# The output stage's stores issued by GpSimd instead of SyncE, and four gathers under way instead of eight

## What was changed

The step `stores` moves from SyncE's program to GpSimd's, with a lag of 12 rounds instead of 10 and behind the gathers of the round. The stores count on four semaphores (`scatter`) that before belonged to the gathers, so the gathers have four semaphores left, and gather t waits for the landing of gather t - 4 instead of t - 8.

```diff
-                got = gather + scatter
+                got, stored = gather, scatter
...
-                    def stores(t):
-                        sp.wait_ge(*done("out_lo", t + 1))
-                        sp.dma_start(out[t * P:(t + 1) * P, :], res[:, t % UNROLL]).then_inc(store[t % UNROLL].handle, 16)
-                    staggered(N_TILES, [(0, load_left), (3, load_rest), (10, stores)])
-                    for s in range(UNROLL):
-                        sp.wait_ge(store[s].handle, store[s].after(16 * N_TILES // UNROLL))
+                    staggered(N_TILES, [(0, load_left), (3, load_rest)])
...
-                    staggered(N_TILES, [(0, gathers)])
+                    def stores(t):
+                        pool.wait_ge(*done("out_lo", t + 1))
+                        pool.dma_start(out[t * P:(t + 1) * P, :], res[:, t % UNROLL]).then_inc(stored[t % UNROLL].handle, 16)
+                    staggered(N_TILES, [(0, gathers), (12, stores)])
+                    for s in range(UNROLL):
+                        pool.wait_ge(stored[s].handle, stored[s].after(16 * N_TILES // UNROLL))
...
-                            dve.wait_ge(*landed(store, t - UNROLL))
+                            dve.wait_ge(*landed(stored, t - UNROLL))
```

## The computation

```python
x_l = (h @ W_l).reshape(n, H, C)              # H = 8 heads of C = 64
x_r = (h @ W_r).reshape(n, H, C)
m = leaky_relu(x_l[src] + x_r[dst], negative_slope=0.2)
alpha = einsum('ehc,hc->eh', m, att)          # src, dst: the edges and one self edge per node
ea = exp(alpha - segment_max(alpha, dst)[dst])
w = ea / maximum(segment_sum(ea, dst)[dst], 1e-16)
out = segment_sum(w[:, :, None] * x_l[src], dst).reshape(n, H * C) + bias
x = elu(out) + x
```

## Where the time went without the edit

| what | value |
| --- | --- |
| median of three runs | 4466.59 us |
| the profiled execution's own time | 4469.37 us |
| its span in the profile | 4467.3 us |
| busy TensorE matmul / VectorE / ScalarE / GpSimd | 3984.2 / 2938.3 / 2409.0 / 2478.2 us |
| DMA, hardware queue / software queue | 645.06 MB / 316.38 MB |
| the last stage's gathers | 80, first issued at 4209.0 us, last at 4421.0 us |

### Its profile

One profiled execution on the slowest core, in us unless ns is written; L12 is line 12 of the kernel. 1 busy time (PEld: TensorE's weight loads), 2 busy tenths in 40 slices (PEclk: granted clock), 3 DMA queues, 4 the chain that ended last, 5 costly groups with the idle time before them and its releaser, 6 DMA issues. The chain is left out here.

```text
span 4467.3 us, 64987 instructions
## 1 busy us (share of the span) xinstructions
PE 3984.2 (89%) x18443; PEld 1932.5 (43%) x18443; DVE 2938.3 (66%) x4935; ACT 2409.0 (54%) x5748; POOL 2478.2 (55%) x2401
## 2 busy tenths in 40 slices
PE   4699999999999999989867589999899979999698
PEld 3244444554445544444411144444355538666232
DVE  8565677446775457767655577677677756777577
ACT  0155566555663346657766666566444433555499
POOL 0000677765770047755477633477688857777232
PEclk6599999999999999999965699999999995998799
DMA  0398676876767766679754489666555547888698
GB/s 5 117 318 295 212 203 201 175 173 199 204 199 234 261 222 201 196 238 304 260 145 135 132 286 300 235 204 196 182 189 189 188 152 205 279 273 267 207 357 308
DMA packets 492100, 965.58 MB, mean 216 GB/s; under 512 B 98638, under 2 KB 101070, under 8 KB 491747
## 3 DMA queue, kind: packets, MB, share of 16 engines
q1 hardware_dynamic: 358772, 645.06, 44.2%
q0 software_dynamic: 132976, 316.38, 24.9%
HBM read 706.13 MB, written 358.38 MB: 238 GB/s over the span
## 5 line engine op out<-in xcount | busy, mean ns | idle before, releaser
L597 PE MATMUL psum<-w_out,ring 128*128 128x512 f16 x5760 | 1332.1, 381 | 69.7 <-DVE ring L1009 65.8
L1208 POOL DMA_INDIRECT ring<-Z,index_d x837 | 839.5, 1003 | 605.6 <-DMA Z<-ring 317.6
L597 PE MATMUL psum<-w_own,room 128*128 128x512 f16 x3840 | 995.7, 381 | 23.6 <-DMA room<-HT 21.3
L1281 DVE SCALAR_TENSOR_TENSOR acc<-psum,inverse_d,acc 128x512 f32 x956 | 718.0, 751 | 354.5 <-PE psum L1227 218.0
L597 PEld LDWEIGHTS psum<-w_out,ring 128*128 128x128 f16 x5760 | 549.7, 98 | 687.1 <-DVE ring L1009 103.0
L1246 ACT ACTIVATE sel_ring<-square,ones 128x128 f16<-128x128 f16 x1195 | 480.0, 402 | 585.8 <-PE psum L1227 583.2
L878 ACT ACTIVATE ring<-psum 128x512 f16<-128x512 f32 x480 | 286.4, 597 | 826.9 <-PE psum L778 813.8
L597 PEld LDWEIGHTS psum<-w_own,room 128*128 128x128 f16 x3840 | 373.6, 98 | 493.6 <-DMA room<-HT 47.5
L1226 PE MATMUL psum<-ring,sel_ring 128*128 128x512 f16 x1076 | 428.6, 398 | 92.4 <-issue 41.3
L1227 PE MATMUL psum<-ring,sel_ring 128*128 128x512 f16 x1076 | 432.6, 402 | 0.0
L1239 ACT ACTIVATE square<-lane_row,minus_d 128x128 f16<-128x128 f32 x956 | 383.6, 402 | 30.2
(11 more groups left out here) (267 smaller groups left out, 6157.9 us busy)
## 6 DMA issues: line engine op xcount, KB each, us to landing
Z<-ring SPq DMA_DIRECT2D x400, 256.0 KB, 4.1
HT<-ring SPq DMA_DIRECT2D x320, 256.0 KB, 3.8
room<-HT SPq DMA_DIRECT2D x320, 256.0 KB
AGG_A<-sums SPq DMA_DIRECT2D x160, 264.0 KB, 4.0
acc<-in_L_gnn_bs SPq DMA_DIRECT2D x160, 256.0 KB, 4.7
X<-acc SPq DMA_DIRECT2D x160, 256.0 KB, 4.0
room<-X SPq DMA_DIRECT2D x160, 256.0 KB, 3.3
acc<-in_x SPq DMA_DIRECT2D x80, 256.0 KB, 5.5
```

The lines of the kernel that those rows point to most:

```text
L597: ins = nc.tensor.matmul(bank_[:], left[:, a, k, :], w[:, b, k, :], start=(k, a, b) == PARTS[0], stop=(k, a, b) == PARTS[-1])
L1208: pool.indirect_dma_start(out=step_rows(st, i), out_offset=None, in_=Z, in_offset=bass.IndirectOffsetOnAxis(ap=st.order["index"][:, i:i + ...
L1281: dve.scalar_tensor_tensor(its, banks[i % 4][:], st.order["inverse"][:, bass.ds(t, 1)], its, ALU.mult, ALU.add)\
```

## A guess before measuring

ScalarE was taken to bound the last stage at 11.7 us per four tiles; a 3.4 us VectorE stall makes 12.6, over some 17 groups 15 us, with queue and lead 17 us: 4484 us, between 4463 and 4508.

## On the chip

The kernel needs nearly the same time, 0.38% more.

The changed kernel takes 4481.57 us, the median of ten runs (4475.69 to 4491.68); the kernel before took 4464.41 us (4459.22 to 4473.47) beside it. The ratio is 1.0038, with a 95% interval of 1.0028 to 1.0047: slower by 17 us.

What follows compares the result with a forecast made beforehand.

Steps and rivals of the forecast that it cites:

- ScalarE bounds the stage: Last stage: ScalarE is busy all 50 us of each steady window, VectorE 39; four tiles take 11.7 us.
- taking the stores off SyncE gains nothing: Last stage: SyncE's stores bound nothing, so moving them off SyncE gains nothing by itself.
- Four gathers instead of eight don't bind: Last stage: four gathers in 11.7 us leave more time than any gather's 7.7 us to landing.
- VectorE has 4.4 us of work between the finish and the reading: VectorE, from a finish's end to reading the gather: 5.25 us, or 4.4 us without 0.84 us waiting for ScalarE.
- The gather needs 7.8 us from there: GpSimd, after the finish: store issue 1.0 us, gather issue 1.0 us and 5.8 us to landing, 7.8 us together.
- VectorE stalls 3.4 us in each group: Last stage: VectorE's 9.2 us plus 3.4 us make four tiles 12.6 us; some 17 of 20 groups, 15 us.
- A few more for the queue: Gather queue: a store's packets ahead of the gather's may add some to the 15 us; no separate size given.
- a few less for VectorE's lead: Last stage: VectorE's lead on ScalarE takes off a few us; the total was put at 17 us.
- The strongest way to the other side: Gathers land in 3.6 us, VectorE needs 10.4 us per four tiles, time stays 4467 us; "the same" had chance 0.30.

## Review

### Why the prediction was right

The prediction was 4484 us, slower by 17 us, and the kernel became slower by 17 us (4464.41 to 4481.57). The main cause is the order on GpSimd: the store of tile t-12 stands ahead of gather t+1 and waits for VectorE's finish (`res`) of that tile, so that gather leaves only two rounds before VectorE reads it, and VectorE stands still for 2.9 us in each group of four tiles that it reads at once. With that store four rounds later and everything else as in the change, the kernel took 4467.32 us, no more than before within 0.15%; with it one round earlier, 4527.29 us. In the traces, the last stage from VectorE's first weighing of gathered rows (`far`) to the end of the span, is 260.4 us long after and 244.4 us before. Of these 16.0 us, 13.5 lie ahead of the start of VectorE's last finish; they come with the order, since with the stores four rounds later that stretch was no longer than before (238.7 us, 241.2 before). The other 2.5 us lie behind it and are not the order's: they come with stores that GpSimd issues.

Point by point:

- *ScalarE bounds the stage, and taking the stores off SyncE gains nothing.* Right. ScalarE was busy for all 50 us of a steady window before, and is so again, with the stores on GpSimd, once they stand four rounds later. The Trainium skill says on its page "Trainium Kernel Development and Optimization", under "Key Constraints", that DMAs issued from different engines run on the same 16 DMA engines, and that issuing from several saves the sequencer's issue time only. The trace agrees: the DMA share of that kernel is 1.00 to 1.01 in a steady window, 1.01 to 1.02 before the change.
- *Four gathers instead of eight don't bind.* Right: with four gathers as the only change, the kernel took 1.0003 times the time of before.
- *VectorE has 4.4 us of work between the finish and the reading.* Right: 4.62 us in the group of the trace after that VectorE begins to read at 4343.44 us, 0.21 of it waiting for ScalarE.
- *The gather needs 7.8 us from there (store 1.0, gather 1.0, landing 5.8).* Near in sum, with terms that are wrong: over the 16 groups from the fifth on, the median is 7.65 us; in the group named it is 7.12. The time to landing counts from the start of the gather's issue (4349.65 to VectorE's next reading at 4355.52 is 5.87 us), so the gather's own 1.0 us was counted twice. Against that, it is 1.25 us from the finish to the gather's start, not 1.0 (0.36 to the store's start, 0.59 for its issue, 0.30 to the gather), and the gather that VectorE waits for, the last of its group, lands in a median of 6.2 us over these groups, not 5.8. The sum also leaves out that GpSimd issues stores and gathers in a row behind the group's first finish: in 13 of the 16 groups the store ahead of that gather starts straight from the issue before it, and GpSimd's own work holds the gather back about as much as the finish does.
- *VectorE stalls 3.4 us in each group, 17 groups feel it, and four tiles take 12.6 us: 15 us.* VectorE's wait is 2.9 us in the mean of 18 groups. Four tiles take (4460.5 - 4216.2)/79 x 4 = 12.4 us, against 11.7 before. From the first weighing to the last finish the stage is 254.7 us long (4216.2 to 4470.9) against 241.2 before (4222.9 to 4464.1): 13.5 us, not 15.
- *A few more for the queue, a few less for VectorE's lead: 17 us.* The total holds, but partly by luck. The queue shows no price in the steady part: with the stores four rounds later the same stores are issued from GpSimd, and ScalarE is busy throughout. The missing 2.5 us lie behind the last finish, which the sum had left out: 4476.6 - 4470.9 = 5.7 us from its start to the end of the span, 3.2 before. The last store's issue starts 1.0 us after that finish began (0.7 on SyncE) and lands 2.3 us later (2.0). Behind that landing stands the `DRAIN` that ends GpSimd's part of the stage (duration in ns, start in us); SyncE's took 7 ns before:

```profile
L1778 POOLq DRAIN  x1: 1597/1597/1597, 4474.5 to 4474.5; - x1
```

With the stores four rounds later these 2.5 us don't go away: it is 6.0 us from the start of the last finish to the end there, and 5.6 with the stores one round earlier; with the stores on SyncE it is 3.2 to 3.3 in each of three kernels.

- *The strongest way to the other side: with less crowded DMA the gather lands in 3.6 us and ScalarE keeps the pace.* It didn't happen. The DMA carried less in the mean (340 GB/s in a steady window, 358 to 362 before), but not while the gathers were under way: over the 5.7 us in which the gather issued at 4349.65 landed, its share was 1.02. With the stores one round earlier, where the mean share fell to 0.74 to 0.81 in four 50 us windows, the gather issued at 4337.26 met a share of 0.87 and the gap behind its landing one of 0.04. The gathers and stores of a group crowd together behind its first finish, so the rest of the time doesn't help them.

The stall passes to ScalarE by way of PSUM: VectorE's `res` comes late, TensorE waits for its bank (17.4 us in the stage), and ScalarE for TensorE's sum (16.3 us, where it had waited 3.4 us for it before). VectorE waits for gathers for 61.2 us in all, 51.7 more than before, and the stage loses only 16: most of the rest is time in which VectorE would have waited for ScalarE anyway. Its wait for ScalarE's exponentials fell from 49.9 to 16.1 us, by 33.8.

The order without the store on the way was run too: with the stores left on SyncE and each gather made to wait for the same finish, the kernel took 4470.65 us, 4 us more than before, and VectorE waited 2.4 us in each group. So the 17 us need the order and, on top of it, the store's issue; 2.5 of them are the end of the stage.

### What to carry to other kernels

In a stage in which an engine only issues DMAs, as GpSimd does here, it still runs its program in order: put behind a wait for the end of the pipeline, a load for its front leaves that much later. When a store moves onto the engine that issues the loads, count the rounds between what the store waits for and the reading of the load behind it. Set the lag so that this is longer than the way from that release to the landing: the store's issue with the gaps around it (1.25 us here) and the load's time to landing, which already holds the load's own issue (6.2 us here), 7.65 us in the median up to VectorE's reading. Here two rounds lost 17 us and one round 60, while six lost nothing that could be measured in the time. And look at the end of the stage apart from its steady part: there the stores on GpSimd cost 2.4 to 2.8 us in the traces, whatever their lag.

### What the runs showed of the hardware

A plain 256 KB store takes GpSimd 0.59 us to issue, and a gap of 0.30 us follows before the next gather (0.49 with the stores four rounds later); SyncE's took a median of 0.43 us. Behind a finish of VectorE that it waits for, a store starts 0.30 us after the finish's end in the changed kernel; in the kernel whose gathers wait for the finish themselves, a gather starts 0.82 us after it.

A gather's median to landing stayed between 5.8 and 6.0 us in all the kernels here, though the DMA share of a 50 us window went from 0.74 to 1.02. That doesn't make landing independent of the load: where the mean was lowest, the DMA was nearly full while gathers were under way (a share of 0.87 over the way of one that landed in 6.1 us) and nearly empty in between (0.04), and the gathers issued into the empty stretches landed in a median of 4.8 us, the others in 5.9 to 6.1.

Where GpSimd issued the last stores, the stage's end took 5.6 to 6.0 us from the start of the last finish, in three kernels, against 3.2 to 3.3 us where SyncE did; 1.6 us of it in the changed kernel, and 1.9 us with the stores four rounds later, are a `DRAIN` on GpSimd behind the last landing.

TensorE's granted clock, 1.00 in the steady windows of before, had a mean of 0.90 and 0.93 in the same windows after, with the waits for VectorE now in each group. It was 0.97 and 0.93 in the kernel with the order alone, which lost only 4 us; no run here separates the clock from the waits.
